# Two halves of a batch through a matrix exponential, with the first half's output between the second half's stages

## What was changed

Slots 0 to 7 (groups 0 and 1) run through all stages first. Groups 2 and 3 follow, and the output steps j = 0 to 3, which need only slots 0 to 7, are laid between their stages, in the queues of all engines. The products w are written as four 64x64 tiles, one for each pair of row half and column half of the array, where they were two; x and its output are laid out for that, in transfers of the same 512 KB. W is loaded in rows of 128, 128 and 33 (with the bias) where it was 97, 96 and 96. The square of v, its norm and the factor from it are moved ahead of other work on ScalarE and VectorE. The bases eq, the signs and uu are formed ahead of the test for rare inputs, which is repeated on that path if it applies. The diff is cut to these parts.

```diff
-KC = N // NC
+KC = 128
+KR = N - 2 * KC
...
-            sp.dma_start(wq[KC:KC + 1, 0, :, :], bd).then_inc(b_in, 16)
-            for n in (0, 2, 1, 3):
-                sp.dma_start(wq[0:KC, :, n, :], wd[:, :, n, :]).then_inc(w_in[n], 16)
-
+            for n in (0, 2):
+                sp.dma_start(wq[:, 0:2, n, :], wd[n, :, :, :]).then_inc(w_in[n], 16)
+            sp.dma_start(wq[0:KR + 1, 2, :, :], wr).then_inc(b_in, 16)
+            for n in (1, 3):
+                sp.dma_start(wq[:, 0:2, n, :], wd[n, :, :, :]).then_inc(w_in[n], 16)
...
+            mid_sum(2)
+            mid_sum(3)
+            low_sum(2)
+            add_main(0)
+            low_sum(3)
+            add_rest(0)
+            add_main(1)
+            add_main(2)
+            add_rest(1)
...
                 act.wait_ge(v1_sb, 2)
+                nc.scalar.activation(vsq, v1, ACT.Square).then_inc(vsq_done, 1)
                 for h in range(2):
                     nc.scalar.activation(zb[h * D:h * D + Q, :, 1, Q:D], v1[h * D + Q:(h + 1) * D, :, :], ACT.Copy).then_inc(b_act, 1)
-                nc.scalar.activation(vsq, v1, ACT.Square).then_inc(vsq_done, 1)
 
...
+            def w_out(j):
+                act.wait_ge(w_mm, j + 1)
+                if j >= 4:
+                    act.wait_ge(o_mm, 4 * (j - 4) + 4)
+                    act.wait_ge(oc_mm, (j - 4) // 2 + 1)
+                for h in range(2):
+                    last = nc.scalar.activation(wst[:, j % 4, h, :], py[h][:, 0:T], ACT.Copy)
+                last.then_inc(w_sb, 1)
...
             sweep(4)
-            deviation()
+            norms()
             sweep(5)
             left_blocks()
+            factors()
             lower_blocks()
-            norms()
             sweep(6)
-            factors()
-            for g in range(NPG):
-                scale_b(g)
+            deviation()
+            scale_b(0)
+            scale_b(1)
...
-            for g in range(NPG):
-                double_sin(1, g)
+            double_sin(1, 0)
+            double_sin(1, 1)
+            base(0)
+            base(1)
+            signs(final)
...
-            v.wait_ge(flags, 1)
-            seldom = v.value_load(rare[0:1, 0:1], min_val=0, max_val=1)
-            v.wait_ge(ex_act, 4 * NPG)
-            v.wait_ge(ex_dve, 5 * NPG)
-            with v.If(seldom):
-                rare_dve(v)
-
             last_double(0)
             last_double(1)
             v.wait_ge(uu_mm, 1)
-            nc.vector.tensor_scalar(uu[:, :], pq[1][:, 0:N], sg[:, 0:1], None, ALU.mult).then_inc(uu_sb, 1)
+            turn().then_inc(uu_sb, 1)
+            scale_b(2)
+            scale_b(3)
+            v.wait_ge(flags, 1)
+            seldom = v.value_load(rare[0:1, 0:1], min_val=0, max_val=1)
+            deeper = v.value_load(more[0:1, 0:1], min_val=0, max_val=1)
+            with v.If(seldom):
+                redo = v.value_load(redo_qr[0:1, 0:1], min_val=0, max_val=1)
+                with v.If(deeper):
+                    deeper_dve(v, 0)
+                with v.If(redo):
+                    redo_dve(v)
+
...
+            outer(2)
+            add(0, 0, 0)
+            add(0, 0, 1)
+            outer(3)
+            add(0, 1, 0)
+            series(2)
+            add(1, 0, 0)
+            add(1, 0, 1)
+            series(3)
+            add(1, 1, 0)
+            double_sin(0, 2)
+            add(2, 0, 0)
+            add(2, 0, 1)
+            double_sin(0, 3)
+            double_sin(1, 2)
+            add(2, 1, 0)
+            double_sin(1, 3)
+            base(2)
+            base(3)
+            add(3, 0, 0)
+            add(3, 0, 1)
             last_double(2)
             last_double(3)
...
+            with v.If(deeper):
+                deeper_dve(v, 1)
+            add(3, 1, 0)
+            for j in range(HG // 2, HG):
+                add(j, 0, 0)
+                add(j, 0, 1)
+                add(j, 1, 0)
+            add(HG - 1, 1, 1)
...
+            def w_product(j):
+
+                if j >= 1:
+                    pe.wait_ge(w_sb, j)
+                for r in range(GB):
+                    for h in range(2):
+                        hs, rows = slice(h * D, (h + 1) * D), slice(r * D, (r + 1) * D)
+                        last = nc.tensor.matmul(py[h][rows, 0:T], ff[hs, j * GB + r, :], y[hs, j, r * T:(r + 1) * T], start=True, stop=True)
+                last.then_inc(w_mm, 1)
+
+            def out_product(j, c):
+
+                if c == 0:
+                    pe.wait_ge(w_sb, j + 1)
+                half = HG // 2
+                for r in range(GB):
+                    rows = slice(r * D, (r + 1) * D)
+                    if j < half and c == 1:
+                        pe.wait_ge(o_dve, 3 * j + r + 1)
+                    elif j > half and c == 0:
+                        pe.wait_ge(o_dve, 3 * j - 2 + r)
+                    elif j >= 1 and not (j == half and c == 1):
+                        if r == 0:
+                            pe.wait_ge(o_dve, 3 * j)
+                        else:
+                            pe.wait_ge(o_act, j)
+                    nc.tensor.matmul(out_bank(j, c, r)[:, :], uu[rows, c * 128:(c + 1) * 128],
...
-            next_sweep(6)
-            y_chunks(6, 1)
+            y_chunks(4, 1)
+            pe.wait_ge(masks, 10)
             pe.wait_ge(vss_sb, 1)
             for h in range(2):
                 last = nc.tensor.matmul(pe_[2 + h][:, 0:NQ], onesm[h * D:(h + 1) * D, :], vss[h * D:(h + 1) * D, :],
                                         start=True, stop=True)
             last.then_inc(vss_mm, 1)
-            y_chunks(7, 1)
-            for g in range(NPG):
-                square(g)
+            y_chunks(5, 1)
+            next_sweep(6)
+            y_chunks(6, 2)
+            square(0)
+            square(1)
+            y_chunks(8, 1)
...
             pe.wait_ge(st_sb, 1)
...
-            y_chunks(18, 2)
-            pe.wait_ge(flags, 1)
-            seldom = pe.value_load(rare[0:1, 0:1], min_val=0, max_val=1)
-            with pe.If(seldom):
-                rare_pe(pe, products)
             last_double(0)
             last_double(1)
...
+            y_chunks(19, 1)
+            square(2)
+            square(3)
+            pe.wait_ge(flags, 1)
+            seldom = pe.value_load(rare[0:1, 0:1], min_val=0, max_val=1)
...
+            pe.wait_ge(final, 6)
+            pe.wait_ge(em_sb, HPG)
+            f_products(0)
+            fourth(2)
+            fourth(3)
+            pe.wait_ge(uu_sb, 1)
+            pe.wait_ge(y_sb, HG)
+            pe.wait_ge(f_dve, 1)
+            w_product(0)
+            outer(2)
+            out_product(0, 0)
+            w_product(1)
+            outer(3)
+            out_product(0, 1)
+            series(2)
+            out_product(1, 0)
+            rest_product(0)
+            series(3)
+            out_product(1, 1)
+            w_product(2)
+            double(0, 2)
+            out_product(2, 0)
+            double(0, 3)
+            w_product(3)
+            double(1, 2)
+            out_product(2, 1)
+            double(1, 3)
+            out_product(3, 0)
             last_double(2)
             last_double(3)
...
+            out_product(3, 1)
+            pe.wait_ge(f_act, 1)
+            w_product(4)
+            out_product(4, 0)
+            w_product(5)
+            out_product(4, 1)
+            out_product(5, 0)
+            w_product(6)
+            rest_product(2)
+            out_product(5, 1)
+            out_product(6, 0)
+            w_product(7)
+            out_product(6, 1)
+            out_product(7, 0)
+            rest_product(3)
+            out_product(7, 1)
```

More of the change, by code:

```diff
@@ L43 @@
 NPG = NQ // PG
+HPG = NPG // 2
+IN_FLIGHT = 6
 Q = 32
@@ L175, in rotation_kernel @@
         b_in = sem("b_in")
-        x_in = [[sem(f"x_in{h}{k}") for k in range(2)] for h in range(2)]
+        x_in = [[sem(f"x_in{j}{c}") for c in range(NM)] for j in range(HG)]
         xc_in = [sem(f"xc_in{t}") for t in range(HQ)]
@@ new lines, in _ @@
+            sp.dma_start(wq[0:KR + 1, 2, :, :], wr).then_inc(b_in, 16)
+            for n in (1, 3):
+                sp.dma_start(wq[:, 0:2, n, :], wd[n, :, :, :]).then_inc(w_in[n], 16)
+            sp.wait_ge(w_in[2], 16)
+            for j in range(HG):
+                for c in range(NM):
+                    n = NM * j + c - IN_FLIGHT
+                    if n >= 0:
+                        sp.wait_ge(x_in[n // NM][n % NM], 16)
+                    sp.dma_start(x[:, j, c, :, :].rearrange("p h t -> p (h t)"), xb_m[j, :, c, :]).then_inc(x_in[j][c], 16)
+                if j % 2 == 1:
+                    sp.dma_start(xc[:, j // 2, :], xb_c[j // 2, :, :]).then_inc(xc_in[j // 2], 16)
@@ L243, in _ @@
+            for j in range(HG):
+                sp.wait_ge(o_dve, 3 * j + 2)
+                sp.dma_start(out_m[j, :, 0, :], x[:, j, 0, :, :].rearrange("p h t -> p (h t)")).then_inc(stored, 16)
                 if j % 2:
-                    sp.wait_ge(o_pool, 3 * (j // 2) + 3)
```

(249 more changed lines are left out.)

303 lines of the change are left out of this document (128 added, 175 removed).

## What the kernel has to compute

```python
U, _ = jnp.linalg.qr(P)                      # P (288, 64)
v = jax.nn.silu(cond) @ W.T + b              # cond (32, 288), W (2016, 288)
A = jnp.zeros((cond.shape[0], D, D))         # D = 64
A = A.at[:, iu, ju].set(v).at[:, ju, iu].set(-v)
R = expm(A)
z = jnp.einsum('btn,nd->btd', x, U)          # x (32, 256, 288)
z_rot = jnp.einsum('btd,bde->bte', z, R)
x_rot = x + jnp.einsum('btd,nd->btn', z_rot - z, U)
```

## The kernel as it stood

| what | value |
|---|---|
| time, median of 3 runs | 114.43 us (113.51 to 117.8) |
| profiled execution: its own time | 115.41 us |
| profiled execution: span | 113.6 us |
| TensorE busy | 100.6 us (89%) |
| VectorE busy | 68.3 us (60%) |
| ScalarE, GpSimd busy | 33.5 us, 34.2 us (30% each) |
| mean granted TensorE clock | 0.969 |
| HBM read, written | 12.01 MB, 9.44 MB |

### One profiled run, no edit

One profiled execution on the slowest core, in us unless ns is written; L12 is line 12 of the kernel. 1 busy time (PEld: TensorE's weight loads), 2 busy tenths in 40 slices (PEclk: granted clock), 3 DMA queues, 4 the chain that ended last, 5 costly groups with the idle time before them and its releaser, 6 DMA issues.

```text
span 113.6 us, 2292 instructions
## 1 busy us (share of the span) xinstructions
PE 100.6 (89%) x884; PEld 50.9 (45%) x885; DVE 68.3 (60%) x222; ACT 33.5 (30%) x68; POOL 34.2 (30%) x61
## 2 busy tenths in 40 slices
PE   5989999979839979999999999499999999999910
PEld 2334333423218477492886676067442443423300
DVE  0185676796996608998386586394256265663900
ACT  4600000044200087971202200700444445333320
POOL 6671000044000000899700000000004845447480
PEclk9999999999996799999999999985999999999999
DMA  1599999999999000000000000000009579989796
GB/s 49 145 276 258 266 397 414 393 406 404 410 401 400 27 0 6 0 3 0 6 0 0 3 6 0 6 0 0 6 7 362 239 307 359 386 328 361 306 407 270
DMA packets 7614, 21.62 MB, mean 190 GB/s; under 512 B 881, under 2 KB 1073, under 8 KB 7601
## 3 DMA queue, kind: packets, MB, share of 16 engines
q1 hardware_dynamic: 7602, 21.45, 51.2%
HBM read 12.01 MB, written 9.44 MB: 189 GB/s over the span
## 4 chain that ended last, share of the span: by engine, by line
PE 74%; DVE 11%; ACT 4%; issue 2%; DMA 2%; POOL 1%; POOLq 1%; SPq 1%; DVEq 0%
PE ps L926 16%; PE ps L1072 14%; PE ps L853 9%; PE ps L1057 7%; PE ps L888 5%; PE ps L936 5%; PE ps L478 4%; PE ps L863 4%; PE ps L1081 3%; PE ps L1036 2%; DVE mid L635 2%; DMA cnd<-cond 2%; PE ps L522 1%; DVE eq L797 1%; DVE zb L684 1%
## 5 line engine op out<-in xcount | busy, mean ns | idle before, releaser
L832 DVE TENSOR_TENSOR x<-ps,x 128x512 f32<-128x512 f32 x24 | 15.1, 684 | 12.5 <-PE ps L1072 12.4
L328 POOL TENSOR_TENSOR x<-x,tmp 128x512 f32<-128x512 f32 x8 | 10.1, 1267 | 39.4 <-ACT tmp L405 39.4
L853 PE MATMUL ps<-x,pcs 128*64 128x512 f32 x64 | 16.6, 613 | 0.0
L1072 PE MATMUL ps<-wst,uu 64*128 64x512 f32 x64 | 16.4, 616 | 0.0
L345 ACT ACTIVATE y<-ps 128x512 f32<-128x512 f32 x8 | 4.8, 599 | 22.4 <-PE ps L863 21.2
L405 ACT ACTIVATE tmp<-ps 128x512 f32<-128x512 f32 x12 | 7.2, 597 | 12.9 <-PE ps L1072 11.3
L316 POOL TENSOR_TENSOR mid<-mid,zb 128x512 f32<-128x512 f32 x4 | 5.0, 1275 | 18.9 <-ACT mid L383 18.9
L1072 PEld LDWEIGHTS ps<-wst,uu 64*128 64x128 f32 x64 | 5.9, 186 | 7.4 <-issue 6.4
L522 PE MATMUL ps<-idle 128*128 128x512 bf16 x24 | 7.7, 444 | 1.5 <-POOL idle L257 1.4
L1057 PE MATMUL ps<-y,ff 64*64 64x256 f32 x64 | 8.4, 387 | 0.0
L926 PEld LDWEIGHTS ps<-r,zz 64*64 64x64 f32 x128 | 6.9, 133 | 1.6 <-issue 1.6
(11 more groups left out here) (147 smaller groups left out, 145.3 us busy)
## 6 DMA issues: line engine op xcount, KB each, us to landing
x<-xb SPq DMA_DIRECT2D x16, 512.0 KB, 5.8
out<-x SPq DMA_DIRECT2D x14, 512.0 KB, 3.0
wq<-wd SPq DMA_DIRECT2D x4, 576.0 KB, 7.7
xc<-xb SPq DMA_DIRECT2D x4, 256.0 KB, 6.3
out<-x SPq DMA_DIRECT2D x4, 256.0 KB, 2.1
out<-xc SPq DMA_DIRECT2D x4, 256.0 KB, 2.5
pcs<-pc SPq DMA_DIRECT2D x1, 96.0 KB, 1.9
pts<-pt SPq DMA_DIRECT2D x1, 72.0 KB, 2.2
```

Source lines behind the costliest of these rows:

```text
L328: nc.gpsimd.tensor_tensor(x[:, j + HG, 1, :], x[:, j + HG, 1, :], tmp[:, (n - 1) % 2, :], ALU.add).then_inc(o_pool, 1)
L832: nc.vector.tensor_tensor(x[:, g, c, :], out_banks[h][c][:, :], x[:, g, c, :], ALU.add).then_inc(o_dve, 1)
L853: last = nc.tensor.matmul(py[j % 2][h * D:(h + 1) * D, :], pcs[:, c, :], x[:, j + h * HG, c, :], start=(c == 0), stop=(j % 2 == 1 and c == 1))
L1072: nc.tensor.matmul(out_banks[h][c][:, :], uu[hs, c * 128:(c + 1) * 128], wst[hs, k % 4, :], start=True, stop=True).then_inc(o_mm, 1)
```

## On the chip

The edit saved 3.1% of the run time.

The change makes the kernel faster, by about half of what was forecast: 110.75 us (median of 4 runs, 110.63 to 110.81) against 114.59 us beside it, a ratio of 0.9694 with a 95% interval of 0.9625 to 0.9763. In the later measurements, on two chips, the kernel before took between 112.39 and 118.18 us from run to run; the changed kernel, timed again on one of them, stayed between 110.63 and 111.45 us.

The account below looks back on a forecast made before the run. TensorE was taken to bound the kernel, busy 100.6 of 113.6 us. From 114.4 us, less 4 (w tiles), 2.5 (early norm) and 2.5 (stretch before the output), plus 2 (hand-offs), gave about 107.5 us, range 103 to 112.5.

Parts of the forecast that it names:

- Four w tiles: In the output steps on TensorE, w drops from 1.08 to about 0.55 us a step, saving some 4 us.
- The early norm: At the kernel's head, forming the norm two sweeps earlier cuts TensorE's waits and gives 2 to 3 us back.
- Squares and fourths of slots 8 to 15: Between 72 and 80 us, before the output, this work fills TensorE's idle time, worth 2 to 3 us.
- New hand-offs: Half stages give less cover and output steps 0 to 3 share two banks, costing 2 us.
- The end stays: After the last product, copy, add and store still take 5.2 us.
- W in 128 rows: Loading W in 128 rows is off the path, as no wait of TensorE is for W.
- The other side: Second-half stages wait for adds queued ahead, some 1 us at each of twelve hand-offs, giving 117 us; chance of slower 0.07.

## Afterwards

### Why the prediction was right in its direction and wrong in its size

The prediction was 107.5 us: 4 us from the tiles of w, 2.5 us from the early norm, 2.5 us from the stretch of test, eq, uu and ff, less 2 us for new hand-offs. It came to 110.75 us. **The main cause of the gain is cheaper TensorE work in the output, 5.0 us less by the traces, and behind it a head in which TensorE stands for 1.4 us where it stood for 3.4. The order of halves, the larger part of the edit, gives nothing of its own: with the tests for rare inputs taken out, it took 108.22 us and the old order 107.02 us.** The forecast failed mainly at two terms: 2.5 us from the stretch before the output came to 0.4 us, and a tail taken as unchanged grew by 1.5 us.

- *Four w tiles save some 4 us.* Right in mechanism, a little too high for w, and incomplete. A w step fell from 1.08 to 0.66 us, 3.4 us over eight steps. The rest of 32 columns fell from 1.06 to 0.66 us, another 1.6 us that the prediction did not see, though the new layout spreads its products over eight tiles too. With every product of w and rest issued twice, 5.2 us more work, the kernel took 119.05 us and TensorE's last product ended 7.8 us later: some 4.6 us by that work and about 3.3 us by a longer stall at the second of the two tests that the halves need and by slower products behind it. So the tiles' time lies on the path.
- *The early norm gives 2 to 3 us.* Right in size: with the old order at the head alone the kernel took 114.19 us by the median (3.4 us more) and at least 112.23 us (1.6 us more than the lowest of the changed kernel, from one run). The mechanism was only half seen. The norm's wait of 2.3 us became a wait of 1.4 us for the lower blocks, so the squares start only 0.9 us sooner (33.55 against 34.43 us). ScalarE scales the first squares ahead of the third y copy, so that the wait of 1.1 us for them is gone. The rest of the 3.4 us between the two traces goes with the clock, 1.00 in that window where it was 0.79: the squares of all four groups took 3.38 us in the trace before and 2.08 us in the kernel with the halves taken back and no test. The kernel before did not lose this last part in every run: at 112.39 us its mean granted clock was 1.00.
- *Squares and fourths of slots 8 to 15 fill the stretch before the output, worth 2 to 3 us.* This is the step that failed: by the two traces the stretch from the fourth powers to ff gave 0.4 us beyond the work that left it, although its granted clock rose from 0.97 to 1.00. TensorE stands for 1.7 us in it in both. I took the idle time there for waits on data that other work can cover (and counted in the first w, which starts at 80.52 us, behind that window). After the change most of it is the jump over the path for rare inputs, which is not taken: with a y chunk and the squares ahead of the test, a wait of 1.4 us still shows, for which the profile names no engine. Without both tests the wait is gone, and the kernel took 108.22 us against 111.0 us beside it, 2.8 us. How much of TensorE's idle time before was the jump too stays open: 1.5 us of it lie at that kernel's test, and the profile puts them down to eq, but no run took the test out of that kernel.
- *New hand-offs cost 2 us.* Right in size: 2.5 us by the balance of the traces. The kind was in part another. The single waits are few (0.3, 0.3, 0.8 and 0.8 us, the last also with the halves taken back). With the tests out, TensorE's last product ended 2.6 us later in the order of halves than in the old one: it stood 1.5 us more and was busy 1.1 us more with the same products. That second part fits the change of the tile's shape at every turn between a stage and an output product. Four matmuls of an output product alone take 1.06 us to the next group, eight in a row 1.92 us, so each turn costs about 0.2 us. A w step takes 0.60 us to the next group where an output product of another shape follows (97.99 to 98.59 us), and 0.48 us where a stage on the same 64x64 tiles does (69.50 to 69.98 us). The Trainium skill, "TensorEngine Tiling (Array Packing)", section "Key Properties", says that changing the tiling mode drains TensorE; the trace agrees that such a change costs time, with those numbers.
- *The end stays.* Wrong: it grew from 5.2 to 6.7 us. The last output steps come 2.5 to 3.1 us apart now that w and rest are cheaper, and their stores queue. With the two stores of step 6 left out the tail was 4.8 us and the kernel 1.8 us faster.
- *W in 128 rows is off the path.* The traces bear it out: in neither does TensorE wait for W. It was not tried alone, and neither was forming eq, the signs and uu ahead of the test.
- *The other side, 117 us with 1 us at each of twelve hand-offs*, did not come: the turns cost 0.2 us, not 1.

One more thing made the sum too hopeful: it took the two stretches with a clock of 0.79 from one execution of 115.41 us as if every run had them, and the kernel before also ran in 112.39 us, at a mean granted clock of 1.00. Against that run the gain is 1.8 us by the lowest times (110.63 us).

Why the order of halves still looked useful at first: with it taken back and a test kept, the kernel took 113.34 us (at least 112.07), since the jump then stalled TensorE for 3.8 us and the clock fell behind it, to 0.82 and 0.76 in the next two windows of 8 us. That took away all that the tiles and the head had gained: beside the kernel before on the same chip the ratio was 1.0015 (0.9962 to 1.0069). With the halves the same jump cost 1.4 us. So with the tests kept the order of halves was worth 1.4 us by the lowest times, through the jump, and what each part of the edit gives depends on what the jump costs beside it. Why the jump is so uneven (1.4, 2.5 and 3.8 us where it showed) is not settled. The stalls of 2.5 and 3.8 us have a packet of the instruction queue within them, and so has the 1.5 us at the test of the kernel before; the stall of 1.4 us has none. The Trainium skill, "Runtime: NRT & Kernel Launch", section "Instruction fetch mechanics", says that a taken branch to a target outside the window already fetched forces a fetch before execution goes on; the packets fit that, but no run here moved the target alone.

### What to carry to other kernels

Before filling an idle stretch with other work, ask who ends it: a wait behind a branch may have no releaser among the engines (the profile calls it "issue"), and taking the branch out shows what it costs. Laying two phases of different tile shapes between each other costs a turn each time, so price it from a short group against a long one of the same products before moving work that was already dense. And when the output gets cheaper for TensorE, check how fast its stores leave: the saving can come back as a tail.

### What the runs showed of the hardware

The jump over a path that is not taken stalled TensorE for 1.4, 2.5 or 3.8 us in kernels that differ little, and the two tests were worth 2.8 us of the changed kernel's 111.0. After stalls of 2.4, 2.5 and 3.8 us products ran at about half speed (1.84 for 1.08 us, 1.97 for 1.08 us, 2.08 for 1.13 us); in the windows of the changed kernel with the stalls of 1.4 us the granted clock was 1.00. The fall does not come in every run: the kernel before, whose trace shows a stall of 2.3 us and a clock of 0.79 in that window, also ran at a mean granted clock of 1.00 (112.39 us).

A turn of TensorE from tiles of one shape to another cost about 0.2 us (four matmuls of 64x128 tiles 1.06 us to the next group, eight in a row 1.92 us). Four 64x64 tiles at a time did a w step in 0.66 us where two took 1.08 us.
